# Scattering expert outputs by token inside the expert loop, and reading them back as contiguous rows on two queues

### What does this kernel compute?

```python
logits = xt @ Wg.T                                   # 2048 tokens x 8 experts
topk_logits, topk_idx = jax.lax.top_k(logits, 2)
w = jax.nn.softmax(topk_logits, axis=-1)
gates = jnp.zeros((T, 8), xt.dtype).at[rows, topk_idx].add(w)
h = jnp.einsum('th,ehi->tei', xt, W1) + b1           # 256 -> 1024
h = jax.nn.gelu(h, approximate=False)
o = jnp.einsum('tei,eih->teh', h, W2) + b2           # 1024 -> 256
y = jnp.einsum('te,teh->th', gates, o)
...
x = _layernorm(x + y)
```

### What was edited?

The routing computes, for each slot, besides the token that it holds a destination row: 128 + token for a token's first choice, 128 + 2048 + token for its second, and row 0 for an empty slot. `y_rows` grows to 33 tiles of rows: one for empty slots, sixteen for each choice. In the expert loop GpSimd both gathers the inputs and scatters the results by an indirect DMA to these rows (SyncE's stores are gone), and a new semaphore `y_free`, raised by GpSimd when a scatter has landed, frees the three result buffers. In the combination the 32 gathers are replaced by eight plain reads of four token tiles each, four on SyncE's queue (first choice) and four on ScalarE's queue (second choice).

```diff
--- before.py
+++ after.py
@@ -1287,7 +1287,7 @@
 
     xT = K.XT[K.cur]
     x_rows = nc.dram_tensor("L3f_x_rows", [TOK, D], F32, kind="Internal").ap()
-    y_rows = nc.dram_tensor("L3f_y_rows", [SLOT_TILES * P, D], F32, kind="Internal").ap()
+    y_rows = nc.dram_tensor("L3f_y_rows", [(2 * NT + 1) * P, D], F32, kind="Internal").ap()
     weights_in = K.weights_in
     ready = K.expert_life is not None
     if not ready:
@@ -1295,7 +1295,7 @@
         K.experts_ahead = ()
     with ExitStack() as es:
         left = Room(early(K, 1040, EARLY - 1040), K.ctxT[:].rearrange("p c b n -> p (c b n)"))
-        slot = left.take("p (i t) -> p i t", 2 * NT, U32, i=2)
+        row_at = left.take("p g -> p g", SLOT_TILES, U32)
         ew = left.take("p (i t) -> p i t", 4 * NT, i=4)
         gates_sum = left.take("p (t e) -> p t e", NT * EXPERTS, e=EXPERTS)
         Wg, b2 = early_gate(K), early_b2(K)
@@ -1307,8 +1307,8 @@
             b1 = sbuf(kept, nc, "b1", [P, EXPERTS * IC])
             token_at = sbuf(kept, nc, "token_at_slot", [P, SLOT_TILES], U32)
             w_at = sbuf(kept, nc, "weights_at", [P, 2, SLOT_TILES], I32)
-            route_tokens(nc, K, w, xT, x_rows, W1, W2, b1, weights_in, slot, ew, token_at, w_at, Wg, gates_sum, left, ready)
-            run_experts(nc, K, x_rows, y_rows, W1, W2, b1, weights_in, token_at, w_at)
+            route_tokens(nc, K, w, xT, x_rows, W1, W2, b1, weights_in, row_at, ew, token_at, w_at, Wg, gates_sum, left, ready)
+            run_experts(nc, K, x_rows, y_rows, W1, W2, b1, weights_in, token_at, row_at, w_at)
 
 
         GT = 4
@@ -1321,13 +1321,7 @@
             st = sbuf(inside, nc, "ln_stats", [P, NT, 9])
             groups = [range(k, k + GT) for k in range(0, NT, GT)]
 
-            @block.gpsimd
-            def _(pool):
-                for k, tiles in enumerate(groups):
-                    for t in tiles:
-                        for i in range(2):
-                            pool.indirect_dma_start(out=Y[:, t, i, :], out_offset=None, in_=y_rows[:, :],
-                                                    in_offset=bass.IndirectOffsetOnAxis(ap=slot[:, i, t:t + 1], axis=0)).then_inc(gathered[k], 16)
+            chosen_rows = lambda i, k: y_rows[(i * NT + k * GT + 1) * P:(i * NT + (k + 1) * GT + 1) * P].rearrange("(t p) d -> p t d", p=P)
 
             @block.tensor
             def _(pe):
@@ -1361,7 +1355,7 @@
                 add_bias(1)
                 for k, tiles in enumerate(groups):
                     dve.wait_ge(s["bias_out"], (k + 1) * GT)
-                    dve.wait_ge(gathered[k], 16 * 2 * GT)
+                    dve.wait_ge(gathered[k], 16 * 2)
                     for i in range(2):
                         for t in tiles:
                             dve.scalar_tensor_tensor(out=K.Xtok[:, t, :], in0=Y[:, t, i, :], scalar=ew[:, 2 + i, t:t + 1], in1=K.Xtok[:, t, :],
@@ -1380,6 +1374,8 @@
             @block.scalar
             def _(act):
                 for k in range(len(groups)):
+                    act.dma_start(Y[:, k * GT:(k + 1) * GT, 1, :], chosen_rows(1, k)).then_inc(gathered[k], 16)
+                for k in range(len(groups)):
                     act.wait_ge(s["turned"], k + 1)
                     act.activation(gT[:, k * GT:(k + 1) * GT, :].rearrange("e t k -> e (t k)"), K.bank[k][0:EXPERTS, :], ACT.Copy).then_inc(s["turned_out"], 1)
                 for k in range(len(groups)):
@@ -1391,20 +1387,22 @@
             def _(sp):
                 rows_of = K.out.rearrange("b (t p) d -> p (b t) d", p=P)
                 for k in range(len(groups)):
+                    sp.dma_start(Y[:, k * GT:(k + 1) * GT, 0, :], chosen_rows(0, k)).then_inc(gathered[k], 16)
+                for k in range(len(groups)):
                     sp.wait_ge(s["normed"], k + 1)
                     sp.dma_start(rows_of[:, k * GT:(k + 1) * GT, :], K.Xtok[:, k * GT:(k + 1) * GT, :]).then_inc(K.stored, 16)
                 sp.wait_ge(K.stored, 16 * len(groups))
 
 
-def route_tokens(nc, K, w, xT, x_rows, W1, W2, b1, weights_in, slot, ew, token_at, w_at, Wg, gates_sum, left, ready):
+def route_tokens(nc, K, w, xT, x_rows, W1, W2, b1, weights_in, row_at, ew, token_at, w_at, Wg, gates_sum, left, ready):
 
 
     PAIRS = 2 * NT
     with ExitStack() as es:
         ints = left.take("p n -> p n", P, I32)
-        token_ints = left.take("p (i t) -> p i t", 2 * NT, I32, i=2)
+        token_ints = left.take("p (i t) -> p i t", 3 * NT, I32, i=3)
         num = left.take("p n -> p n", P)
-        place = left.take("p (i t) -> p i t", 2 * NT, i=2)
+        place = left.take("p (i t) -> p i t", 3 * NT, i=3)
         L = left.take("p (t e) -> p t e", NT * EXPERTS, e=EXPERTS)
         top = left.take("p (t e) -> p t e", NT * 8, e=8)
         at = left.take("p (t e) -> p t e", NT * 8, U32, e=8)
@@ -1436,8 +1434,9 @@
             @block.gpsimd
             def _(pool):
                 pool.iota(ints[:], pattern=[[1, P]], base=0, channel_multiplier=0).then_inc(s["counted"], 1)
-                pool.iota(token_ints[:, 0], pattern=[[1, NT]], base=0, channel_multiplier=0).then_inc(s["counted"], 1)
-                pool.iota(token_ints[:, 1], pattern=[[0, NT]], base=0, channel_multiplier=1).then_inc(s["counted"], 1)
+                for i in range(2):
+                    pool.iota(token_ints[:, i], pattern=[[1, NT]], base=i * NT + 1, channel_multiplier=0).then_inc(s["counted"], 1)
+                pool.iota(token_ints[:, 2], pattern=[[0, NT]], base=0, channel_multiplier=1).then_inc(s["counted"], 1)
 
             @block.tensor
             def _(pe):
@@ -1469,7 +1468,7 @@
                     f(*args)
                     dve.drain()
 
-                dve.wait_ge(s["counted"], 3)
+                dve.wait_ge(s["counted"], 4)
                 dve.tensor_copy(num, ints)
                 dve.tensor_copy(place[:], token_ints[:])
                 dve.wait_ge(s["scored"], 1)
@@ -1529,7 +1528,6 @@
                 for i in range(2):
                     dve.reduce_sum(sl[:, 0, i], one[:, i], AX)
                 dve.drain()
-                dve.tensor_copy(slot[:], sl[:, 0])
 
                 hi, lo = sl[:, 1], sl[:, 2]
                 step(dve.tensor_scalar, hi, sl[:, 0], -(P / 2 - 0.5), 1.0 / P, ALU.add, ALU.mult)
@@ -1541,11 +1539,11 @@
                 step(dve.tensor_tensor, hi_hot[:, :, 0], middle(num[:, 0:SLOT_TILES], PAIRS), inner(flat(hi), SLOT_TILES), ALU.is_equal)
                 for i in range(2):
                     v = hi_hot[:, i * NT:(i + 1) * NT]
-                    dve.tensor_tensor(v[:, :, 1], v[:, :, 0], inner(place[:, 1], SLOT_TILES), ALU.mult)
+                    dve.tensor_tensor(v[:, :, 1], v[:, :, 0], inner(place[:, 2], SLOT_TILES), ALU.mult)
                 dve.drain()
                 for i in range(2):
                     v = hi_hot[:, i * NT:(i + 1) * NT]
-                    ins = dve.tensor_tensor(v[:, :, 0], v[:, :, 0], inner(place[:, 0], SLOT_TILES), ALU.mult)
+                    ins = dve.tensor_tensor(v[:, :, 0], v[:, :, 0], inner(place[:, i], SLOT_TILES), ALU.mult)
                 ins.then_inc(s["hot_done"], 1)
 
                 step(dve.tensor_tensor, passed[:], middle(past, SLOT_TILES), inner(num[:, 0:SLOT_TILES], EXPERTS), ALU.is_le)
@@ -1555,11 +1553,14 @@
                 step(dve.tensor_copy, w_at[:], found[:, 0:2])
                 dve.wait_ge(s["found"], 1)
                 step(dve.tensor_copy, found[:, 0:2], K.bank[7][:, 0:2 * SLOT_TILES].rearrange("p (a g) -> p a g", a=2))
-                step(dve.scalar_tensor_tensor, found[:, 0], found[:, 0], float(P), found[:, 1], ALU.mult, ALU.add)
-                dve.tensor_copy(token_at[:], found[:, 0])
-
-
-def run_experts(nc, K, x_rows, y_rows, W1, W2, b1, weights_in, token_at, w_at):
+                dve.scalar_tensor_tensor(row_at[:], found[:, 0], float(P), found[:, 1], ALU.mult, ALU.add)
+                step(dve.tensor_scalar, found[:, 2], found[:, 0], NT + 0.5, float(NT), ALU.is_gt, ALU.mult)
+                step(dve.tensor_tensor, found[:, 0], found[:, 0], found[:, 2], ALU.subtract)
+                step(dve.tensor_scalar, found[:, 0], found[:, 0], 1.0, 0.0, ALU.subtract, ALU.max)
+                dve.scalar_tensor_tensor(token_at[:], found[:, 0], float(P), found[:, 1], ALU.mult, ALU.add)
+
+
+def run_experts(nc, K, x_rows, y_rows, W1, W2, b1, weights_in, token_at, row_at, w_at):
 
 
 
@@ -1574,29 +1575,39 @@
         W1t = K.XT[0].rearrange("p c t -> p (c t)")[:, 0:EW]
         Yt = free.take("p (q d) -> p q d", 3 * D, q=3)
         bt = free.take("p (q m) -> p q m", 3 * IC, q=3)
-        names = "gathered0 gathered1 gathered2 stored0 stored1 stored2 x_turned x_out w_set b_set h_done gelu_done down_done y_out"
+        names = "gathered0 gathered1 gathered2 stored0 stored1 stored2 x_turned x_out w_set b_set h_done gelu_done down_done y_out y_free"
         with phase(nc, K.sems, names) as (block, s):
             gathered = [s["gathered0"], s["gathered1"], s["gathered2"]]
```

(28 more changed lines are left out.)

### What does the profiler show before the change?

One profiled execution on the slowest core, in us unless ns is written; L12 is line 12 of the kernel. 1 busy time (PEld: TensorE's weight loads), 2 busy tenths in 40 slices (PEclk: granted clock), 3 DMA queues, 4 the chain that ended last, 5 costly groups with the idle time before them and its releaser, 6 DMA issues. The chain is left out here.

```text
span 3264.7 us, 53416 instructions
## 1 busy us (share of the span) xinstructions
PE 2824.3 (87%) x18536; PEld 1728.8 (53%) x18537; DVE 1866.7 (57%) x4567; ACT 1584.1 (49%) x4331; POOL 678.6 (21%) x756
## 2 busy tenths in 40 slices
PE   7778988659999998679889999999988879959993
PEld 4635653425555555346555553455633455659992
DVE  5645765548787775758566642266423547743334
ACT  5425963227777774851246432154421539813331
POOL 3120021112112110112036520066300003301113
PEclk9878999679999999889999999999999989969996
DMA  1000020200000001000010010000000000141112
GB/s 71 3 15 5 2 85 0 71 0 1 2 2 1 2 2 63 1 14 2 17 41 1 1 64 0 7 1 1 1 29 13 7 23 2 79 170 37 35 33 83
DMA packets 36130, 80.64 MB, mean 25 GB/s; under 512 B 9089, under 2 KB 24530, under 8 KB 32050
## 3 DMA queue, kind: packets, MB, share of 16 engines
q1 hardware_dynamic: 30962, 64.68, 5.5%
q0 software_dynamic: 4368, 11.93, 1.3%
q10 hardware_dynamic: 560, 0.93, 0.1%
HBM read 63.18 MB, written 14.02 MB: 24 GB/s over the span
## 5 line engine op out<-in xcount | busy, mean ns | idle before, releaser
L2562 ACT ACTIVATE scores<-scores,min 128x128 f32<-128x128 f32 (+7 forms) x256 | 198.5, 775 | 86.7 <-DVE min L2545 82.6
L2543 DVE TENSOR_SCALAR zero_marks<-psum 128x128 f32<-128x128 f32 (+7 forms) x256 | 192.1, 750 | 67.8 <-PE psum L2475 65.9
L2545 DVE CUSTOM_DVE_ANT_0 scores<-psum,zero_marks 128x128 f32<-128x128 f32 (+7 forms) x256 | 194.1, 758 | 29.9 <-issue 0.9
L2482 PE MATMUL psum<-ident,scores 128*128 128x128 f32 x1152 | 172.9, 277 | 16.6 <-ACT probsT L2579 13.7
L2579 ACT ACTIVATE probsT<-psum 128x128 f32<-128x128 f32 (+7 forms) x256 | 163.0, 637 | 32.1 <-PE psum L2482 31.6
L4006 PE MATMUL psum<-Hn,W 128*128 128x512 f32 x384 | 169.9, 606 | 7.6 <-PEq L54 7.6
L1701 ACT ACTIVATE XT<-psum,early_weights 128x128 f32<-128x128 f32 x312 | 89.0, 368 | 176.2 <-PE psum L1621 176.2
L1621 PE MATMUL psum<-early_weights,XT 128*128 128x128 f32 x1248 | 150.8, 280 | 6.1 <-issue 3.2
L2482 PEld LDWEIGHTS psum<-ident,scores 128*128 128x128 f32 x1152 | 123.3, 141 | 55.9 <-issue 30.3
L1621 PEld LDWEIGHTS psum<-early_weights,XT 128*128 128x128 f32 x1248 | 145.9, 195 | 13.0 <-issue 11.9
L3854 POOL TENSOR_TENSOR probs<-probs,stat 128x512 f32<-128x512 f32 (+1 forms) x128 | 123.2, 986 | 99.6 <-DVE stat L3818 97.0
(11 more groups left out here) (628 smaller groups left out, 6728.5 us busy)
## 6 DMA issues: line engine op xcount, KB each, us to landing
W<-in_L3f_W SPq DMA_DIRECT2D x16, 1024.0 KB, 13.1
L3f_y_rows<-early_weights SPq DMA_DIRECT2D x39, 128.0 KB, 1.7
early_weights<-in_L2f_Wqkv SPq DMA_DIRECT2D x2, 1536.0 KB
W<-in_L2f_W SPq DMA_DIRECT2D x2, 1536.0 KB
XT<-in_xT SPq DMA_DIRECT2D x1, 2048.0 KB, 10.1
Xtok<-in_xtok SPq DMA_DIRECT2D x1, 2048.0 KB
L0f_rows<-Xtok SPq DMA_DIRECT2D x4, 512.0 KB, 2.9
W<-in_L0f_W SPq DMA_DIRECT2D x2, 1024.0 KB
```

Of the source, the lines that this page charges most:

```text
L2482: ins = pe.transpose(turned[:, kt * P:(kt + 1) * P], Sc[:, i % ROT, kt * P:(kt + 1) * P], K.ident[:])
L2543: dve.tensor_scalar(zero[:, i % 2, 0:n], sc(i)[:, 0:n], 0.0, -NEG, ALU.is_equal, ALU.mult)
L2545: dve.tensor_tensor_reduce(Sc[:, i % ROT, 0:n], sc(i)[:, 0:n], zero[:, i % 2, 0:n], 1.0, -NEG, ALU.add, ALU.min, low[:, i % ROT:i % ROT + ...
L2562: act.activation(p, p, ACT.Exp, bias=low[:, i % ROT:i % ROT + 1], scale=-1.0, accum_out=sums[:, u % 2, h:h + 1]).then_inc(s["exp_done"], 1)
```

### How fast was the old version?

| | before |
|---|---|
| median of 3 runs | 3268.74 us |
| profiled execution, its own time | 3266.73 us |
| its span in the profile | 3264.7 us |
| mean granted TensorE clock | 0.924 |
| TensorE busy | 2824.3 us (87%) |
| VectorE busy | 1866.7 us (57%) |
| GpSimd busy | 678.6 us (21%) |
| expert loop, first gather to last result out of PSUM | 2901.7 to 3200.3 us |
| from there to the end | 64.4 us |

### What happened to the run time?

The edit hardly moved the run time (-0.30%).

The kernel takes 3259.24 us (3256.66 to 3262.91, seven runs) against 3268.74 us (3264.37 to 3273.45): a ratio of 0.9970, with a 95% interval of 0.9958 to 0.9981. It is faster by 9.5 us, inside the range, but the forecast gain was 16.7 us.

The account below looks back on a forecast made before the run. VectorE was taken to be held back by GpSimd's gathers in the combination, TensorE to set the loop's period. About 19 us gained (15 and 4), 2 given back: 3268.7 - 19 + 2 = 3252 us, 8 times in 10 between 3246 and 3261.

Parts of the forecast that it names:

- VectorE's combination no longer runs beside gathers on GpSimd: Combination: four groups need about 31 us of VectorE work against 46.3; some 15 us of waits, put down to gathers, go.
- The handover from the loop to the combination: Behind the loop: last store lands after 2.7 us plus a handover, instead of 1.7; about 1.2 us given back.
- The first weighted sum: Start of the combination: first megabyte there some 8 us after the phase starts, not 12.4; another 4 us off.
- The loop: Expert loop: TensorE's 7.3 us period has room for a scatter and a gather; nothing expected, give or take 2 us.
- The routing: Routing: three more small VectorE steps, about 0.7 us given back.
- The rival, a loop stretched by writes to one row: Expert loop: empty slots' writes take turns, 1 us more on each of 39 tiles, about 3291 us; slower 0.05.

### Why was the prediction right in direction and range, and only half right in size?

The forecast was 3252 us, 16.7 us less than before; measured were 3259.24 us, 9.5 less. The gain comes from the combination, where VectorE's four groups of weighted sums and layer norm took 31.2 us instead of 46.3; about a third of that was lost again where the expert loop hands over to the combination, 7.9 us instead of 2.4.

- **Main cause of the gain: VectorE's combination no longer runs beside gathers on GpSimd. Right, with its size; how the gathers act was left open.** Forecast were about 31 us for the four groups instead of 46.3; measured were 31.2. The forecast put the waits down to the gathers and checked only that the plain reads bring a group's rows in time, as if VectorE had waited for rows. For that alone the size would have been luck: in the kernel before, 2.3 us were a wait for a gather and 13 us idle time with no cause that the profile shows, 11 of them while GpSimd issued gathers and 2 behind the last one. When the changed kernel was given 32 useless gathers beside its plain reads, the four groups took 50.0 us although VectorE waited for no DMA in them. The idle time lies in VectorE's DRAINs (waits for its own earlier work), up to 8.1 us long beside the useless gathers against 2.7 at most in the changed kernel. The Trainium skill, page "SBUF — State Buffer", section "Who interferes with whom", says that VectorE and GpSimd share a pair of SBUF ports and that, when VectorE runs in a mode that uses both of its port pairs, the one that issues first keeps the shared pair for its whole instruction while the other blocks. No run here shows whether VectorE was in such a mode; the traces agree that it is held up beside GpSimd's work, but not on the length: one stall of 5.5 us spans four GpSimd instructions of 0.96 us, and the first group ran undisturbed beside the same gathers. What in the gathers does it, their issuing or their traffic, stays open.
- **The handover from the loop to the combination: the mis-sized term.** Forecast was 1.2 us more, for a scatter that lands 1 us later than a plain store. Measured were 7.9 us instead of 2.4 between the last copy out of PSUM and the first transpose, 5.5 us more. The landing was close to the forecast of 2.7 us: SyncE saw the last scatter done 3.2 us after its start. But the phase ends only when GpSimd has drained, that is, is through with its own earlier work, and its DRAIN behind the last scatter lasted 7.6 us, 4.2 us beyond the landing. The forecast has no term for this. Before the change that DRAIN (5.4 us) began 37 us ahead of the end of the loop's last copy. With the results of the last two tiles stored by SyncE, so that the last scatter came two tiles sooner, the handover took 2.5 us; the kernel took 3249.09 us, 10.2 less than the changed kernel, of which the handover explains 5.4. With every empty slot writing to a row of its own the handover stayed at 8.0 us.
- **The first weighted sum: mis-sized too.** Forecast was a start 8 us after the phase's, because the first megabyte of expert outputs should be there by then; it came at 11.4 us, a gain of 1.0 instead of 4.4. The data were not the limit: with the sums put ahead of the bias adds the first one started after 6.7 us, when its data came. The forecast looked at the transfer alone and left out the other chain that the first sum waits for: transposes of the gates, their copies on ScalarE and the bias products on TensorE. In the kernel before this chain ended 6.4 us after the first transpose, with a granted TensorE clock of 0.92 over that time, and would not have been in the way; the change itself made it longer. ScalarE issued four reads for 4.4 us ahead of its copies, and the products ran mostly at a granted clock of 0.50. With ScalarE's reads issued late the sum still came after 11.4 us, and the products then ran at 0.50 throughout. Why the clock was lower is not shown. Putting the sums first didn't shorten the combination either (42.3 us against 42.6), as 3.0 us of bias adds then lie behind the sums instead of in the wait.
- **The loop: right.** A scatter and a gather of GpSimd fit into a tile's 7.3 us; GpSimd still idled 214 us. The loop took 301.3 us in the profiled execution against 298.7, and 297.6 to 300.0 us in five variants of the changed kernel; without the first two up products it is 288.0 to 288.3 us in all of them, and the granted clock of these two rose sooner or later.
- **The routing: right.** 0.7 us were forecast for three more small steps on VectorE; the stretch in which they lie took 2.4 us instead of 1.7.
- **The rival, a loop stretched by writes to one row: not seen.** From the third tile on a tile took 7.2 to 7.4 us in both kernels.

The sum, behind the last copy out of PSUM: 17.8 us forecast (15 and 4 gained, 1.2 given back), less 4.3 for the handover and 3.4 for the first sum, is 10.1; measured were 10.5.

### What carries over to other kernels?

When work moves to another engine, price not only its instructions in the loop but what that engine must finish before a phase can end: the DRAIN behind the last indirect DMA on GpSimd cost 5.5 us at the border, though the loop had room for all 39. And when the wait that ended last is taken away, list every other chain that the waiting instruction needs, each with its own clock and queue, before crediting the whole wait. In this combination gathers on GpSimd cost VectorE time beside them even where nobody waited for their data (50.0 us instead of 31.2); the contiguous reads on other queues did not.

### What was not expected of the hardware?

- GpSimd's DRAIN at the end of the loop lasted 5.4 us behind a gather and 7.5 to 7.6 us behind a scatter; behind the last scatter it ended 4.2 us after SyncE had seen the data landed.
- VectorE's DRAINs grew to 6.6 us beside needed gathers and to 8.1 us beside useless ones, but only some 15 to 21 gathers after the first (by the times at one gather each 1.26 us); until then the same DRAINs lasted 1.0 to 2.1 us.
- ScalarE's queue needed 4.4 us to issue four reads of 512 KB with rows of 1 KB (3.7 to 4.2 us in the variants), 2.6 us of it for one of them, and ScalarE did nothing else meanwhile.
